# Scaling the values by the key norms: from one GpSimd multiply to 32 ScalarE activations a group, in a gated delta-rule block with a quantised linear layer

## The diff under test

GpSimd's multiply of 128x1024 values, `scale_values`, goes away. ScalarE does the same product in 32 activations (Copy with a per-partition scale) of 128x32, one for each head quarter q and chunk c: 16 in slot 20, 16 in slot 21, in each body that has a front. They stand behind the recurrence step and the other work of their slot. `kscale_made` now counts only the norms (`key_norms` stays on GpSimd); a new signal `values_scaled` counts the two halves, and TensorE (first chunk of the next body), VectorE (`turn_values`) and `scale_o` wait for it.

```diff
+        values_scaled = signal("values_scaled", 2)
...
-        kscale_made = signal("kscale_made", 2)
+        kscale_made = signal("kscale_made", 1)
...
@@ scale_o
-            eng.wait_ge(kscale_made.sem, kscale_made.after(last_front(back(g, -1)), 2))
+            eng.wait_ge(values_scaled.sem, values_scaled.after(last_front(back(g, -1)), 2))
...
@@ TensorE, read_state
                 if c == 0:
-                    pe.wait_ge(kscale_made.sem, kscale_made.after(g, 2))
+                    pe.wait_ge(values_scaled.sem, values_scaled.after(g, 2))
...
@@ ScalarE
+            def scale_values(g, qs):
+
+                s = kscale_made
+                act.wait_ge(s.sem, s.after(g, 1))
+                act.wait_ge(vtok_made.sem, vtok_made.after(g, 1))
+                act.wait_ge(z_full.sem, z_full.after(back(g, 2), NC))
+                for q in qs:
+                    for c in range(NC):
+                        last = act.activation(kv_tok[parity(g)][:, q, c], v_tok[:, q, c], ACT.Copy, scale=k_norm[:, q, c:c + 1])
+                last.then_inc(values_scaled.sem, 1)
...
                     if n in (15, 22):
                         gate_silu(g0, (15, 22).index(n))
+                    if n in (20, 21):
+                        scale_values(g0, (0, 1) if n == 20 else (2, 3))
...
@@ VectorE, turn_values
-                dve.wait_ge(kscale_made.sem, kscale_made.after(back(g, 1), 2))
+                dve.wait_ge(values_scaled.sem, values_scaled.after(back(g, 1), 2))
...
@@ GpSimd
-            def blocks_times(dst, src, scale):
-                return pool.tensor_tensor(dst.rearrange("p a b e -> p (a b) e"), src.rearrange("p a b e -> p (a b) e"),
-                                          scale.rearrange("p a b -> p (a b)")[:, :, None].broadcast_to([P, Q4 * NC, C]), ALU.mult)
-
-            def scale_values(g):
-                s = kscale_made
-                pool.wait_ge(s.sem, s.after(g, 1))
-                pool.wait_ge(vtok_made.sem, vtok_made.after(g, 1))
-                pool.wait_ge(z_full.sem, z_full.after(back(g, 2), NC))
-                blocks_times(kv_tok[parity(g)][:], v_tok[:], k_norm[:]).then_inc(s.sem, 1)
...
-                if front:
-                    scale_values(g0)
```

## What the kernel has to compute

```python
h = layernorm(x)
q = l2norm(silu(conv4(h @ Wq))) / sqrt(32)
k = l2norm(silu(conv4(h @ Wk)))
v = silu(conv4(h @ Wv))
gate, beta = h @ Wg, sigmoid(h @ Wb)
for t in range(T):                       # per head, S is 32 x 32
    err = (v[t] - k[t] @ S) * beta[t]
    S = S + outer(k[t], err)
    o[t] = q[t] @ S
o = rmsnorm(o) * nw * silu(gate)
x1 = x + layernorm(o @ Wo)
out = x1 + layernorm(mx_fp6(layernorm(x1)) @ mx_fp6(W).T + bias)
```

## Where the time went without the edit

| | |
|---|---|
| median of 3 runs | 681.27 us (680.1 to 681.28) |
| profiled execution | 681.85 us; span of its slowest core 680.0 us |
| spans of the 8 cores | 672.2 to 680.0 us |
| TensorE (PE) busy | 562.5 us, 83% |
| VectorE (DVE) busy | 537.9 us, 79% |
| ScalarE (ACT) busy | 305.6 us, 45% |
| GpSimd (POOL) busy | 293.1 us, 43% |
| chain that ended last | DVE 43%, PE 28%, issue 10%, ACT 10%, POOL 8% |
| mean granted TensorE clock, core 4 | 0.925 |

### One profiled run, no edit

How to read it: one execution, slowest core, us unless ns; L and a number is a source line. 1 busy time by engine, 2 the same in 40 slices (tenths; PEclk the granted TensorE clock), 3 DMA queues, 4 the chain that set the end, 5 groups by cost and what they waited for, 6 DMA issues and landing times.

```text
span 680.0 us, 32882 instructions; the slowest of 8 cores (672.2 to 680.0 us)
## 1 busy us (share of the span) xinstructions
PE 562.5 (83%) x14475; PEld 387.2 (57%) x14475; DVE 537.9 (79%) x1292; ACT 305.6 (45%) x891; POOL 293.1 (43%) x411
## 2 busy tenths in 40 slices
PE   1268447978699789999899989998999899959995
PEld 0155235756476567557765766566756765645542
DVE  1686896879887896899979997998799979965552
ACT  2246231654247437643574348434843474233321
POOL 4004424033765516362737263725552555262341
PEclk9977767987899889999999999998999999969998
DMA  6600010012000200000200020002000100020001
GB/s 188 217 1 1 2 32 1 4 35 67 2 3 5 65 3 3 4 3 20 80 4 4 19 80 6 3 18 80 4 3 4 65 4 4 17 81 4 20 32 46
DMA packets 10324, 21.05 MB, mean 31 GB/s; under 512 B 963, under 2 KB 963, under 8 KB 10182
## 3 DMA queue, kind: packets, MB, share of 16 engines
q1 hardware_dynamic: 10182, 18.95, 8.9%
HBM read 14.75 MB, written 4.19 MB: 28 GB/s over the span
## 4 chain that ended last, share of the span: by engine, by line
DVE 43%; PE 28%; issue 10%; ACT 10%; POOL 8%; DMA 1%; POOLq 0%; SPq 0%; DVEq 0%; ACTq 0%
DVE outer L1130 10%; DVE inv L1134 10%; PE bank L510 6%; ACT z_q L836 6%; DVE acc L1043 5%; PE bank L512 5%; PE bank L511 5%; POOL k_norm L1457 4%; PE chain_ps L557 3%; PE bank L545 3%; DVE inv L1114 2%; DVE inv_t L1140 2%; PE o_ps L557 2%; DVE v_tok L1107 1%; DVE k_tok L1100 1%
## 5 line engine op out<-in xcount | busy, mean ns | idle before, releaser
L1043 DVE SCALAR_TENSOR_TENSOR acc<-bank,params,acc 128x255 f32<-128x255 f32 (+2 forms) x288 | 118.6, 469 | 0.0
L1134 DVE TENSOR_TENSOR inv<-inv,outer 128x30 f32<-128x30 f32 (+14 forms) x240 | 88.6, 369 | 8.0
L1130 DVE TENSOR_TENSOR outer<-inv 128x30 f32<-128x30 f32 (+14 forms) x240 | 88.6, 369 | 6.8
L759 ACT ACTIVATE u_sb<-chain_ps 128x128 f32<-128x128 f32 x64 | 17.9, 280 | 114.5 <-PE chain_ps L557 114.4
L603 PE MATMUL bank<-w_o,o_gated 128*128 128x512 f32 x128 | 65.7, 630 | 3.3 <-DVE acc L1043 1.9
L623 PE MATMUL bank<-w_f,late_rows 128*128 128x512 f32 x128 | 64.8, 632 | 0.0
L545 PE MATMUL bank<-kq 32*32 32x64 f32 x2048 | 56.7, 223 | 2.6 <-issue 2.6
L755 ACT ACTIVATE rhs<-chain_ps 128x128 f32<-128x128 f32 x64 | 17.8, 278 | 78.2 <-PE chain_ps L557 78.2
L763 ACT ACTIVATE state<-state_ps 128x128 f32<-128x128 f32 x64 | 17.6, 275 | 77.3 <-PE state_ps L557 77.1
L557 PE MATMUL chain_ps<-rhs,inv_t 32*32 32x32 f32 x2048 | 31.6, 199 | 25.0 <-DVE inv_t L1145 22.8
L1489 POOL TENSOR_TENSOR o_rstd<-o_var,minus_half 128x16 f32<-128x16 f32 x16 | 46.5, 2917 | 13.3 <-DVE o_var L1156 13.2
(11 more groups left out here) (183 smaller groups left out, 1519.6 us busy)
## 6 DMA issues: line engine op xcount, KB each, us to landing
x_in<-in_x_dram SPq DMA_DIRECT2D x8, 512.0 KB, 4.5
late_rows<-in_x_dram SPq DMA_DIRECT2D x7, 512.0 KB, 5.8
out_dram<-late_rows SPq DMA_DIRECT2D x12, 256.0 KB, 2.1
late_rows<-in_L_attn_Wk_dram SPq DMA_DIRECT2D x4, 256.0 KB, 5.3
late_rows<-in_L_attn_Wq_dram SPq DMA_DIRECT2D x4, 256.0 KB, 8.2
late_rows<-in_L_attn_Wv_dram SPq DMA_DIRECT2D x4, 256.0 KB, 8.0
late_rows<-in_L_attn_Wg_dram SPq DMA_DIRECT2D x4, 256.0 KB, 8.4
z_q<-in_L_ffn_weight_dram SPq DMA_DIRECT2D x2, 512.0 KB, 6.7
```

The lines of the kernel that those rows point to most:

```text
L1043: dve.scalar_tensor_tensor(a[:, m, lag:], b[:, m, 0:G - lag], conv_w[:, t, 2 * half + m, j:j + 1], a[:, m, lag:], ALU.mult, ALU.add).then_ ...
L1130: dve.tensor_tensor(o, inv[:, j + 1:, j:j + 1].broadcast_to([P, n, j]), inv[:, j:j + 1, 0:j].broadcast_to([P, n, j]), ALU.mult).then_inc(s ...
L1134: dve.tensor_tensor(inv[:, j + 1:, 0:j], inv[:, j + 1:, 0:j], o, ALU.add).then_inc(s.sem, 1)
```

## Measured

The edit cost 5.8% of the run time.

The changed kernel took 720.45 us (median of 4, 718.52 to 722.76) against 681.27 us: a ratio of 1.058, interval 1.054 to 1.062. It is 39 us slower, where 16 were forecast and 706 was the upper bound. In some executions the cores of one die run at a lower clock and the kernel takes some per cent longer; the ratios leave these out, and of the five kernels further down they are 706.54 us (values transposed early), 709.72 and 711.44 us (half as many activations, median of all four 703.65) and 719.75 us (GpSimd held back).

What follows compares the result with a forecast made beforehand. VectorE's elimination and inverse transpose were taken to bound the body's end; ScalarE's added wait and activations would cost 12 + 1.8 - 1.5, about 12 us, plus 4 to 8 if the lower clock came often: 697 us, range 690 to 706.

Steps and rivals of the forecast that it cites:

- The first solve comes 2.4 us late: Passage to the next body: late `u_sb` puts the next `rhs` at 397.1, past the 3.6 us slack; first solve 2.4 us late.
- 10.25 us from `v_tok` to the `rhs`: End of a body, ScalarE's chain: from `v_tok` at 386.85 through two activation runs and `u_sb` to the next `rhs` at 397.1.
- 3.2 us from `u_sb` to `rhs`: Last link of that chain: `u_sb` of chunk 7 at 393.95, the next body's `rhs` 3.2 us later.
- For bodies 2 to 6 together the prediction had 12 us: Passages out of bodies 2 to 6: each of the five pays 2.4 us, 12 us together, clock apart.
- the lateness is paid one for one: TensorE behind the first solve: its order is nearly packed, so the 2.4 us delay counts in full.
- Bodies 0 and 1 gain 1.3 us at most: Bodies 0 and 1: the recurrence is absent or far ahead, so they gain at most 1.3 us.
- VectorE gains 1.3 us a body: VectorE's `outer` step: if GpSimd's multiply caused its 1.66 us by overlap, removing it gains 1.3 us a body.
- The lower clock adds 4 to 8 us: TensorE after longer idling: lower clock in half of the bodies or more would add 4 to 8 us.
- ScalarE's chain stays hidden, 671 us: Rival at the body's end: VectorE also late, only 1.3 us a body for 8 bodies counts, 671 us; faster 0.05.
- The size of sixteen activations: ScalarE's new work: each of the two runs of sixteen activations takes 3.37 us.

## Review

### Why the prediction was wrong: the direction was right, the chain ended one step too early

**The main cause.** The change puts 6.8 us of activations between two steps of the recurrence in ScalarE's in-order program, and lets them begin only when VectorE has transposed the values, which is late in the body. The next body's first solve then starts 11 to 17 us behind `v_tok`; the inverse used to release it at 7.9 in most bodies. On the slowest core the passages of bodies 0 to 6 into the next grew by 38.2 us together, that of body 7 by 2.9, and the span by 39.4; work of GpSimd on the bias (below) adds 5.1, and the rest of the span gave 6.8 back. It takes both parts (each ratio is to the kernel before on the same chip, 681.3 us on one and 685.7 on the other): with the wait alone the kernel took 680.5 us (0.994 of the time before); with the 32 activations but the values transposed six slots earlier, 676.8 us (0.987); with both, 720.5 us (1.058). With half as many activations behind the same wait the ratio was 1.016.

**"The first solve comes 2.4 us late": the step that failed.** The prediction ended its chain at the next `rhs` (the right side that the first solve reads) and let the solve follow at once. Its chain up to there was near: 10.25 us from `v_tok` to the `rhs`, measured 9.9 to 10.7 in five of the eight bodies of core 4 and 12.2 to 12.6 in bodies 0, 2 and 5. Two of its terms were off, in opposite ways: a sum of squares, `square_f` of slot 20 (0.57 us), that stood ahead of the recurrence's step and was overlooked, and 3.2 us from `u_sb` to `rhs`, which measured 2.3 at the full clock, since TensorE had done the products of slot 22 already. But TensorE's program has twelve products of the key projection (`k1.0`) between reading the state and the solve. In the kernel before they were over well ahead of the inverse, so they showed as free (TensorE, core 4):

```profile
391.04 0.28 PE L510 MATMUL bank<-x_hi,w_k_hi 128*128 128x256 f16 x1
...
392.35 0.27 PE L510 MATMUL bank<-x_hi,w_k_hi 128*128 128x256 f16 x1 [0.81 <-issue]
...
394.77 0.45 PE L557 MATMUL chain_ps<-rhs,inv_t 32*32 32x32 f32 x32 [1.28 <-DVE inv_t L1145]
```

Now they stand behind the late `rhs`, 1.3 us at the full clock and 2.6 at the lower one. In some bodies a stall comes on top, 1.60 us in the body that the prediction worked out. So the passage cost 5.0 us there and not 2.4. Where it met neither the lower clock nor a stall (body 6 of core 6) it cost 3.3. For bodies 2 to 6 together the prediction had 12 us, apart from the clock, and on the slowest core they measured 30.5. Moved behind the solve, the twelve products saved nothing (724.9 us, ratio 1.060): the state of chunk 0 came as late as without the move, so they are a term of the sum in either place.

One of the five bodies has a term of its own. In body 2 ScalarE sums the rows of the last layer's weight between the two halves of the activations, 2.9 us; the prediction took all five for alike. On core 4 this passage met neither the lower clock nor a stall, and cost 6.0 us where such a one cost 3.3. That the lateness is paid one for one was right in the main: the stretches between the passages got only 1.4 us shorter in sum, or 6.5 without the bias work.

**"Bodies 0 and 1 gain 1.3 us at most": wrong, and it hid 13 us, before any is given back.** The prediction looked for a recurrence in body 0, found none, and took the activations as free. But body 1 reads the values that body 0 scales. There ScalarE also sums the rows of an output weight between the two halves (core 6, changed kernel):

```profile
103.02 3.50 ACT L839 ACTIVATE kv_tok<-v_tok,k_norm 128x32 f32<-128x32 f32 x16 [15.38 <-DVE v_tok L1121]
106.42 0.61 ACT L800 ACTIVATE late_rows<-w_o 128x512 f32<-128x512 f32 x1
...
109.91 3.48 ACT L839 ACTIVATE kv_tok<-v_tok,k_norm 128x32 f32<-128x32 f32 x16
```

So the passage, taken from VectorE's `x_lo` step 3.8 us ahead of the end of the transpose, took 18.7 us to the solve and not 13.2: 5.6 us more. The passage out of body 1 grew by 2.1. And body 1 itself grew by 5.1 us on this core, 5.4 on core 4, through GpSimd. GpSimd's multiply had waited for `v_tok`, and that wait also held back what stands behind it: in body 1, eleven instructions on the bias, 13 us. Without the multiply they run during VectorE's elimination. From the timeline of core 4, VectorE, before and after, the same step:

```profile
163.29 0.41 DVE L1130 TENSOR_TENSOR outer<-inv 128x240 f32<-128x240 f32 x1
```

```profile
169.48 1.24 DVE L1144 TENSOR_TENSOR outer<-inv 128x240 f32<-128x240 f32 x1
...
169.26 1.20 POOL L1435 TENSOR_TENSOR bias_row<-bias_row,bias_mid 3x512 f32<-3x512 f32 x1
```

With only an empty wait put back at that place in GpSimd's program, the kernel took 715.9 us (ratio 1.044), and the stretch in question was back from 23.9 to 18.5 us, as in the kernel before. A removed wait started work that collided with the engine that sets the pace.

**"VectorE gains 1.3 us a body": right, and of no use.** The `outer` step behind the transpose took 1.66 us beside GpSimd's multiply and takes 0.30 without it. So that overlap was its cause. The Trainium skill, SBUF — State Buffer, "Who interferes with whom" and "SBUF: two separate sides", has VectorE and GpSimd share one port pair under an exclusive lock, which a VectorE operation with two SBUF inputs needs too when the GpSimd operation reads SBUF; the traces agree with that, in the 1.66 us step here and the 1.24 us steps beside the bias work. But the inverse was no longer what ended last, and VectorE spent 1.25 us of the 1.3 waiting for the solve of chunk 7 before it turned the inverse. They could count only where the values were transposed early, in the kernel with 676.8 us.

**"The lower clock adds 4 to 8 us": the right sign, size not settled.** TensorE waited 4.05 us for the `rhs` of chunk 7, and in the 8.5 us behind that its granted clock was 0.82 on average. In bodies where the solve's inputs were computed at 1.2 GHz the `rhs` came 10.7 us behind `v_tok`, at 2.4 GHz 9.9, and `k1.0` took twice as long. An estimate from these rows is 2.1 us (0.8 and 1.3) for a passage that runs through at the lower clock. No run changed the clock alone, so its share of the 39 us stays open; what it cost inside the passages is a part of their 38 us and not beside them.

**"ScalarE's chain stays hidden, 671 us".** It was not hidden in any passage: the solve came behind the inverse by 3.4 to 9.2 us in all eight. The time comes near, though, as soon as the values are there early: 676.8 us, with the solve 1.2 to 5.8 us behind the inverse in seven of eight passages.

**The size of sixteen activations was right.** 3.4 us were taken from equal activations elsewhere in the trace, and 3.41 measured, 0.213 us each from start to start (a single one lasts 0.308 us, and they overlap). With 128x64 the eight took 1.91 us, 0.239 each, so that double the columns cost 12% more. The Trainium skill, VectorE: DVE Perf Modes, "The TRN2 errata", gives ScalarE a cost of 224 cycles plus one for each element at 1.2 GHz, from SBUF to SBUF; an estimate from that is 0.213 and 0.240 us, and the traces agree, as a distance from start to start.

### What to carry to other kernels

When work moves into the in-order program of an engine that also carries a recurrence, follow the chain past the first late value to the instruction that the next stage begins with, and add all that stands between them in the other engine's order: what was free beside a wait is a term of the sum once the wait is gone. Do it for every body on its own: two here carried other work of some 3 us at the same place. Ask of the moved work when its input is ready, and move the producer first; here one line (the transpose six slots earlier) turned 5.8% slower into 1.3% faster. And when a wait is removed from an engine off the path, look at what stood behind it, since it now starts earlier and may collide with the engine that sets the pace.

### What the runs showed of the hardware

In some passages TensorE stalled with no wait that the profile shows: 0.46 to 2.21 us inside the twelve products of `k1.0`, and up to 3.10 us while it read the state ahead of them. In the kernel before there is such a stall of 0.81 us in the same products, hidden by the wait for the inverse. In the microsecond ahead of the 1.60 us stall one 16 KB packet of the instruction queue moved, while data transfers kept the DMA engines 91% busy:

```profile
q1 hardware_dynamic: 142, 0.26, 91.0%
q8 instruction: 1, 0.02, 6.2%
```

Data transfers are not needed for it. In body 1 of the same core the same products stalled for 1.37 us, and in the 5 us up to that one (189 to 194 us) one packet of instructions moved and nothing else:

```profile
193.97 0.29 PE L511 MATMUL bank<-x_hi,w_k_hi 128*128 128x256 f16 x1 [1.37 <-issue]
```

```profile
q8 instruction: 1, 0.02, 1.7%
```

An instruction load that comes late would explain both, but no run changed the loads, so this is argued and not shown.
